# Keys of each head by VectorE's block transpose from a second load of the context, in place of TensorE transposes

## The diff under test

The context is loaded a second time into `keys`, by four DMAs per batch, each a quarter of the columns (128 floats, 512 bytes to a row) into 32 partitions. VectorE then transposes 32x32 blocks straight into `k_t`, both pairs, two instructions of 128x512 per batch. For this a head's number is split the other way round (`h = hl * G + g`), so queries, the last context row, the value columns and the rows of the output weights are taken in that order. TensorE's context transposes and both copies go, and the PSUM bank they used becomes a fourth stage bank; the transposed queries become a stage of their own. Steps of many stages, and the order of the first loads, are moved as well.

```diff
+ SELF, SOFT, SOFT_EXP, SOFT_SUM, SOFT_SCALE, SOFT_TURN, SOFT_PLACE, AV, OUT, X2, SCALE3, TURN3, GATE, CHOOSE, RANK,
+ QUERIES) = (
+    -4, -1, -5, 0, 0, 5, 3, 5, 5, 5, 11, 15, 16, 20, 23, 19, 40, 40, 47, 47, 48, 51, 54, 57, 55, 60, 82, 87, 91, 96, 110, 120, 122, -46)
-SCORE_AT = (0, 4)
-TURN_C_AT = (2, 7)
+SCORE_AT = (0, 5)
+KEYS_AT = (1, 6)
+KEYS_LOAD_AT = 6
 TURN_P_AT = (5, 10)
-ATTEND_AT = (10, 15)
+ATTEND_AT = (8, 16)
...
+    keys = [sbx(f"keys{i}", [P, C2, P // HD, G, HD]) for i in range(2)]
...
-    prob_bank, context_bank, att_bank, banks = psum[0], psum[1], psum[2], psum[3:6]
+    prob_bank, att_bank, banks = psum[0], psum[1], psum[2:6]
...
+        def load_keys(b):
+            until.wait_ge(keys_turned, 2 * (b - 2) + 2)
+            for hl in range(HL):
+                src = ins["ctx_1024"][b, 0:C2 * P, hl * G * HD:(hl + 1) * G * HD].rearrange("(n j c) d -> j c n d", j=HD, c=C2)
+                dst = keys[b % 2][hl * HD:(hl + 1) * HD, :, :, :, :].rearrange("p c n g d -> p c n (g d)")
+                sp.dma_start(dst, src).then_inc(keys_loaded[b % 2], 16)
...
-        load_context(0)
+        load_keys(0)
         sp.dma_start(last_rows[0:B, :], ins["ctx_1024"][:, J - 1, :]).then_inc(last_loaded, 16)
-        load_context(1)
         load_weight(staged_b[:, :, 0:DQ], "L0_attn_Wd_q_w", staged_b_loaded)
         load_weight(staged_b[:, :, DQ:2 * DQ], "L0_attn_Wd_kv_w", staged_b_loaded)
+        load_keys(1)
+        load_context(0)
...
             if k == 2 and 1 <= b and b + 3 < B:
                 load_context(b + 3)
+            if k == KEYS_LOAD_AT and b + 2 < B:
+                load_keys(b + 2)
...
-        def turn_context(b, pair):
...
-                    done = pe.transpose(context_bank[:, at:at + P], context[b % 4][:, c, g * P:(g + 1) * P], ident)
-            done.then_inc(context_turned, 1)
...
-                        place, at = hl ^ g, g * P + bl * S
-                        done = pe.matmul(att_bank[hl * HD:(hl + 1) * HD, at:at + S], context[b % 4][:, c, g * P + hl * HD:g * P + (hl + 1) * HD],
+                        place, at, h = hl ^ g, g * P + bl * S, hl * G + g
+                        done = pe.matmul(att_bank[hl * HD:(hl + 1) * HD, at:at + S], context[b % 4][:, c, h * HD:(h + 1) * HD],
...
-        def move_keys(b, pair):
-            until.wait_ge(context_turned, 2 * b + pair + 1)
+        def turn_keys(b, pair):
+            until.wait_ge(keys_loaded[b % 2], 16 * HL * (b // 2 + 1))
             if b:
                 until.wait_ge(scored, 2 * b - 1 + pair)
-            dve.tensor_copy(k_t[pair][:, :, 0:C2 * P], context_bank[:, :].rearrange("p (g n) -> p g n", g=2)).then_inc(k_moved[pair], 1)
+            src = keys[b % 2][:, :, :, :, :].rearrange("p c n g d -> p (c n) g d")[:, :, 2 * pair:2 * pair + 2, :]
+            dst = k_t[pair][:, :, 0:C2 * P].rearrange("p g (n j) -> p n g j", j=HD)
+            dve.transpose(dst, src).then_inc(keys_turned, 1)
```

More of the change, by code:

```diff
@@ L38 @@
 (INVERT, PLACE_LAST, PLACE_INV, X_BIAS, SPREAD, SPREAD_INV, ATT, ATT_INV, ATT_HI, ATT_LO, XOUT, X1, SCALE1, TURN1, QKV, OUT_BIAS, TURN_Q, TURN_K,
- SELF, SOFT, SOFT_EXP, SOFT_SUM, SOFT_SCALE, SOFT_TURN, SOFT_PLACE, AV, OUT, X2, SCALE3, TURN3, GATE, CHOOSE, RANK) = (
-    -7, -1, -5, 3, 0, 4, 2, 4, 8, 5, 10, 14, 15, 19, 23, 25, 34, 39, 43, 45, 47, 49, 49, 55, 55, 60, 83, 87, 87, 96, 110, 113, 119)
-MEASURE_X, SCALE_X = 2 * STEPS + 6, 2 * STEPS + 10
+ SELF, SOFT, SOFT_EXP, SOFT_SUM, SOFT_SCALE, SOFT_TURN, SOFT_PLACE, AV, OUT, X2, SCALE3, TURN3, GATE, CHOOSE, RANK,
+ QUERIES) = (
+    -4, -1, -5, 0, 0, 5, 3, 5, 5, 5, 11, 15, 16, 20, 23, 19, 40, 40, 47, 47, 48, 51, 54, 57, 55, 60, 82, 87, 91, 96, 110, 120, 122, -46)
+MEASURE_X, SCALE_X = 2 * STEPS + 2, 2 * STEPS + 14
 LAST_STEP = TILE * T + RANK + 2
-SCORE_AT = (0, 4)
-TURN_C_AT = (2, 7)
+SCORE_AT = (0, 5)
+KEYS_AT = (1, 6)
+KEYS_LOAD_AT = 6
 TURN_P_AT = (5, 10)
-ATTEND_AT = (10, 15)
-KEEP_AT = (4, 10)
-QUERIES_AT = 10
-DVE_KEYS = (1,)
+ATTEND_AT = (8, 16)
+KEEP_AT = (0, 6)
 DVE_PROB = (0,)
@@ L74 @@
          + [("k", c) for c in range(G)] + [("v", c) for c in range(G)] + [("bias", i) for i in range(4)])
-UNIT_AT = [2, 3, 4, 6, 8, 10, 11, 13, 14, 15, 16, 17, 18, 20, 22, 23, 25, 27, 29, 31, 33, 35, 36, 37, 39]
+UNIT_AT = (2, 4, 5, 6, 8, 9, 10, 11, 12, 13, 14, 15, 16, 17, 19, 24, 27, 29, 30, 33, 34, 35, 37, 38, 39)
 CUTS = ([("q", c) for c in range(G)] + [("rot", 0)] + [("xout", c) for c in range(G)] + [("k", 0), ("rot", 1)] + [("k", c) for c in range(1, G)]
         + [("v", c) for c in range(G)] + [("out", c) for c in range(G)])
-ROT_K_AT, TABLES_AT, BIAS_END_AT, OUT_CUT_AT, ZERO_AT = 21, 14, 42, 44, 60
+ROT_K_AT = 18
+TABLES_AT, BIAS_END_AT, OUT_CUT_AT, ZERO_AT = 14, 42, 44, 60
 def constant_table():
@@ L193, in program @@
     w_lo = {n: sba(f"{n}_lo", [P, G, w], F32R) for n, w in widths}
-    x_tile = [sba(f"x_tile{i}", [P, D]) for i in range(4)]
+    x_pair = sba("x_pair", [P, 2, D])
+    x_tile = [sba(f"x_tile{i}", [P, D]) for i in range(2)] + [x_pair[:, i, :] for i in range(2)]
     norm_x, norm_w, norm3 = (sba(n, [P, D]) for n in ("norm_x", "norm_w", "norm3"))
@@ L232, in program @@
     rot_q, rot_k = sba("rot_q", [P, 2, 2, ROPE]), sba("rot_k", [P, G, 2, ROPE])
-    down = [sbx("down0", [P, 2, D]), late[:, 4:6, :]]
+    down = [x_pair, late[:, 4:6, :]]
     staged_c, staged_d = sbx("staged_c", [P, G, D]), late[:, 0:4, :]
@@ L243, in program, with by_head, by_group @@
     psum = [ctx.enter_context(nc.psum_tensor(f"bank{i}", [P, 512], F32)) for i in range(6)]
-    prob_bank, context_bank, att_bank, banks = psum[0], psum[1], psum[2], psum[3:6]
+    prob_bank, att_bank, banks = psum[0], psum[1], psum[2:6]
+    def by_head(t_):
+        return t_.rearrange("p (q g d) -> p q g d", q=HL, g=G)
+    def by_group(t_):
+        return t_.rearrange("p (g q d) -> p q g d", q=HL, g=G)
     def grid4(t_):
@@ L274, in program @@
     queries_turned, queries_placed = signal("queries_turned"), signal("queries_placed")
-    context_turned, scored, prob_turned, attended = (signal(n) for n in ("context_turned", "scored", "prob_turned", "attended"))
-    k_moved, prob_moved = ([signal(f"{n}{i}") for i in range(2)] for n in ("k_moved", "prob_moved"))
+    keys_turned, scored, prob_turned, attended = (signal(n) for n in ("keys_turned", "scored", "prob_turned", "attended"))
+    keys_loaded, prob_moved = ([signal(f"{n}{i}") for i in range(2)] for n in ("keys_loaded", "prob_moved"))
     k_last_moved = signal("k_last_moved")
@@ L313, in emptied_unit @@
         return {"down": down_moved, "k": k_summed, "bias": bias_moved}[kind], c + 1
-    bank_of = {"spread": 0, "xout": 1, "norm": 2, "qkv0": 0, "qkv2": 0, "out": 0, "inv": 1, "gate": 1, "av": 1, "qkv1": 1, "q": 1, "k": 1, "norm3": 2, "rank": 2, "qkv3": 2, "self": 2}
-    step_of = {"spread": SPREAD, "inv": SPREAD_INV, "xout": XOUT, "norm": TURN1, "qkv0": QKV, "qkv1": QKV + 4, "qkv2": QKV + 8, "qkv3": QKV + 12,
+    bank_of = {"queries": 1, "spread": 1, "xout": 0, "norm": 2, "qkv0": 2, "qkv2": 0, "out": 0, "inv": 2, "gate": 1, "av": 3, "qkv1": 3, "q": 3, "k": 2, "norm3": 3, "rank": 1, "qkv3": 2, "self": 3}
+    step_of = {"queries": QUERIES, "spread": SPREAD, "inv": SPREAD_INV, "xout": XOUT, "norm": TURN1, "qkv0": QKV, "qkv1": QKV + 4, "qkv2": QKV + 8, "qkv3": QKV + 12,
                "q": TURN_Q, "k": TURN_K, "self": SELF, "av": AV, "out": OUT, "norm3": TURN3, "gate": GATE, "rank": RANK}
-    emptied = {"spread": spread_used, "inv": att_used, "xout": x1_made, "norm": norm_lo, "q": q2_moved, "self": soft_shifted, "av": self_lo,
+    emptied = {"queries": queries_placed, "spread": spread_used, "inv": att_used, "xout": x1_made, "norm": norm_lo, "q": q2_moved, "self": soft_shifted, "av": self_lo,
                "out": x2_made, "norm3": x3_moved, "gate": gate_used, "rank": rank_used}
@@ L343, in load_context @@
             sp.dma_start(context[b % 4][:, :, :], src).then_inc(context_loaded[b % 4], 16)
+        def load_keys(b):
[4 more added lines that the diff above has]
+                sp.dma_start(dst, src).then_inc(keys_loaded[b % 2], 16)
         def load_x(t):
+            if t >= 2:
+                until.wait_ge(unit_done, UNITS.index(("rot", 0)) + 1)
             if t >= 4:
@@ L355, in sync_program @@
         sp.dma_start(consts[:, :], ins["const"][:, 0:kept_columns]).then_inc(const_loaded, 16)
-        load_context(0)
+        load_keys(0)
         sp.dma_start(last_rows[0:B, :], ins["ctx_1024"][:, J - 1, :]).then_inc(last_loaded, 16)
-        load_context(1)
         load_weight(staged_b[:, :, 0:DQ], "L0_attn_Wd_q_w", staged_b_loaded)
         load_weight(staged_b[:, :, DQ:2 * DQ], "L0_attn_Wd_kv_w", staged_b_loaded)
+        load_keys(1)
+        load_context(0)
         load_weight(staged_c[:, 2:4, :], "L0_attn_Wq_r_w", staged_c_loaded)
         load_weight(staged_c[:, 0:2, :], "L0_attn_Wu_q_w", staged_c_loaded)
-        load_context(2)
+        load_context(1)
         load_weight(staged_a[:, :, :], "L0_xattn_W_out", staged_a_loaded)
```

(80 more changed lines are left out.)

## The program it belongs to

```python
q = x.reshape(b, i, heads, d).transpose(0, 2, 1, 3)        # x already layer-normed; 16 heads of 32
k = context.reshape(b, j, heads, d).transpose(0, 2, 1, 3)  # 257 rows of context
v = k
attn = softmax(einsum("bhid,bhjd->bhij", q, k) * d ** -0.5)
out = einsum("bhij,bhjd->bhid", attn, v)
x = x + out.transpose(0, 2, 1, 3).reshape(b, i, dm) @ W_out.T + b_out
```

## The kernel as it stood

| | |
|---|---|
| median of 3 runs | 945.68 us (943.44 to 948.03) |
| profiled execution | 948.28 us, span 946.1 us |
| TensorE matmul busy | 853.3 us (90%), 11224 instructions |
| TensorE weight loads | 644.3 us (68%) |
| VectorE | 523.7 us (55%) |
| ScalarE | 436.3 us (46%) |
| GpSimd | 314.5 us (33%) |
| DMA | 40074 packets, 85.40 MB |
| chain that ended last, by engine | PE 72%, DVE 9%, ACT 8%, issue 6%, POOL 3% |

### One profiled run, no edit

One profiled execution on the slowest core, in us unless ns is written; L12 is line 12 of the kernel. 1 busy time (PEld: TensorE's weight loads), 2 busy tenths in 40 slices (PEclk: granted clock), 3 DMA queues, 4 the chain that ended last, 5 costly groups with the idle time before them and its releaser, 6 DMA issues.

```text
span 946.1 us, 27317 instructions
## 1 busy us (share of the span) xinstructions
PE 853.3 (90%) x11224; PEld 644.3 (68%) x11224; DVE 523.7 (55%) x1127; ACT 436.3 (46%) x1083; POOL 314.5 (33%) x661
## 2 busy tenths in 40 slices
PE   5997989999999999999999999999976459999998
PEld 3554767767686776868777686777765347777775
DVE  2565456565656656566665656656543343554552
ACT  2444455555645555464555646455532123343332
POOL 2022323233332323232332423233231045666553
PEclk9998999999999999999999999999987569999999
DMA  9512121112212112122212212211050189433330
GB/s 316 185 47 58 46 78 60 58 60 78 69 58 80 57 58 84 55 69 70 68 58 66 82 54 65 77 58 58 2 189 12 42 280 387 130 94 99 111 93 3
DMA packets 40074, 85.40 MB, mean 90 GB/s; under 512 B 9230, under 2 KB 10510, under 8 KB 39952
## 3 DMA queue, kind: packets, MB, share of 16 engines
q1 hardware_dynamic: 34048, 71.58, 23.1%
q0 software_dynamic: 3680, 10.23, 3.2%
q10 hardware_dynamic: 2224, 1.86, 0.7%
HBM read 75.27 MB, written 10.22 MB: 90 GB/s over the span
## 4 chain that ended last, share of the span: by engine, by line
PE 72%; DVE 9%; ACT 8%; issue 6%; POOL 3%; ACTq 1%; DMA 0%; DVEq 0%; POOLq 0%
PE bank L414 9%; PE scores L1351 9%; PE bank L1366 8%; PE bank L416 7%; PE bank L415 7%; PE scores L459 6%; PE bank L472 4%; PE bank L447 4%; PE bank L408 3%; PE bank L485 3%; ACT soft_block L764 3%; ACT prob L717 2%; DVE negmax L919 2%; POOL operand_lo L1156 2%; PE bank L623 2%
## 5 line engine op out<-in xcount | busy, mean ns | idle before, releaser
L717 ACT ACTIVATE prob<-scores,negmax 128x257 f32<-128x257 f32 x256 | 119.3, 472 | 161.9 <-DVE negmax L919 160.9
L919 DVE TENSOR_REDUCE negmax<-scores 128x2 f32<-128x514 f32 x128 | 88.2, 689 | 151.4 <-PE scores L459 151.4
L414 PE MATMUL bank<-qkv_hi,operand_hi 128*128 128x396 f32 x256 | 103.0, 402 | 0.0
L1351 PEld LDWEIGHTS scores<-rows_t,w 128*128 128x128 f32 x736 | 87.7, 196 | 11.6 <-issue 10.5
L415 PE MATMUL bank<-qkv_lo,operand_hi 128*128 128x396 f32 x256 | 88.9, 347 | 0.0
L416 PE MATMUL bank<-qkv_hi,operand_lo 128*128 128x396 f32 x256 | 88.8, 347 | 0.0
L459 PE MATMUL scores<-k_t,q_t 32*32 32x257 f32 x2048 | 86.9, 395 | 1.9 <-ACT prob L717 0.5
L1351 PE MATMUL scores<-rows_t,w 128*128 128x128 f32 x736 | 87.9, 279 | 0.7 <-ACT rows_t L1389 0.7
L447 PE MATMUL bank<-consts,context 128*128 128x128 f32 x512 | 79.7, 279 | 4.5 <-ACT k_t L702 4.4
L1366 PE MATMUL bank<-w_all,hidden 128*128 x184 | 82.8, 592 | 0.0
L472 PE MATMUL bank<-consts,prob 128*128 128x128 f32 x512 | 81.1, 281 | 0.0
(11 more groups left out here) (211 smaller groups left out, 1744.0 us busy)
## 6 DMA issues: line engine op xcount, KB each, us to landing
context<-in_ctx SPq DMA_DIRECT2D x64, 512.0 KB, 3.8
w_all<-in_L_ffn_W SPq DMA_DIRECT2D x16, 1024.0 KB, 8.3
b<-in_L_ffn_b SPq DMA_DIRECT2D x23, 256.0 KB
x_tile<-in_x SPq DMA_DIRECT2D x16, 256.0 KB, 3.8
x_scratch<-x_tile SPq DMA_DIRECT2D x16, 256.0 KB, 2.0
soft_block<-in_L_xattn_W_out SPq DMA_DIRECT2D x1, 1024.0 KB, 12.1
late<-in_L_attn_Wk_r_w SPq DMA_DIRECT2D x1, 1024.0 KB, 14.4
soft_block<-in_L_attn_Wo_w SPq DMA_DIRECT2D x1, 1024.0 KB, 5.1
```

Of the source, the lines that this page charges most:

```text
L414: pe.matmul(to, op_hi[op][:, c, :], w_hi[name][:, c, columns], start=(c == 0), stop=False)
L717: act.activation(prob[pair][:, gg, :], scores[:, gg, 0:J], ACT.Exp, bias=negmax[b % 2][:, g:g + 1], accum_out=sums[t % 2][:, g, bl:bl + 1] ...
L919: dve.tensor_reduce(negmax[b % 2][:, 2 * pair:2 * pair + 2], scores[:, :, 0:J], AX.X, ALU.max, negate=True).then_inc(maxed, 1)
L1351: done = pe.matmul(scores[:, m // 2, (m % 2) * P:(m % 2 + 1) * P], w1[h * G + k][:, m * P:(m + 1) * P], rows_t[h][:, k, :], start=(k == 0) ...
```

## Forecast, written ahead of the run

The prediction took TensorE to bound the kernel where the change acts; 945.7 - 55 (transposes) + 6 (VectorE) + 4 (start) = 901, less perhaps 9 for dropped waits and the fourth bank, gave 892 us, range 868 to 925.

## Measured

The edit saved 4.0% of the run time.

The changed kernel takes 907.9 us (median of 4 runs, 904.5 to 909.5) against 944.6 us for the kernel before on the same chip: ratio 0.960, 95% interval 0.956 to 0.964, a gain of 36.7 us. The profiled execution has a span of 906.5 us.

What follows compares the result with a forecast made beforehand.

Steps and rivals of the forecast that it cites:

- TensorE bounds the stages, and 55 us come off it, nearly all on the path: Stages between 265 and 660 us: TensorE 95% busy; removing 128 groups of context transposes at 0.43 us saves 55 us.
- VectorE's added work costs 6 us: Chain of score maxima: TensorE may wait where a key transpose precedes a maximum, 0.1 us per batch of 64, 6 us.
- the bad case: VectorE's busy sum: 653 us if block transposes went at what the prediction called twice the copy's rate, instead of 567 us.
- The second load has room in the middle: Middle stretch, DMA: the second load adds 33.5 MB in 512-byte rows; the queue uses 19% of the engines, leaving room.
- The rival way: Key loads: slow 512-byte rows delay VectorE's maxima, a batch takes 0.3 us longer, ending near 965 us; slower had chance 0.08.
- The start costs 4 us: Start: DMA engines already 82% busy; two batches of keys push the weights back by 4 us, all charged.
- The dropped waits and the fourth bank give back 9 us: Stage banks: dropped waits for the single context bank and the fourth stage bank give back perhaps 9 us.

## Looking back

### Why the prediction was right in its direction and wrong in several of its steps

The time was forecast as 892 us, range 868 to 925; it was 907.9, a gain of 36.7 us of the 53.7 forecast. The way to it was largely another one, and that the time fell inside the range is in good part luck: two large errors in the sum nearly cancel.

**Main cause of the measured outcome.** Without its context transposes TensorE is busy 4.4 us less in each tile of four batches (39.1 to 34.75), and the new order of steps with the fourth stage bank lets 2.85 us of that through: a tile takes 38.15 instead of 41.0 us, and with 12 such tiles this is 34 us of the gain. In the old order none of it comes through. With the context loaded twice and transposed by VectorE, but with the old steps and three stage banks, the kernel took 945.5 us (ratio to before 1.001, 0.998 to 1.004) and a tile 40.9 us: TensorE was idle 2.0 us more per tile than before the change, and busy 2.25 us longer than in the changed kernel for the same matmuls.

Most of those 2.25 us are the clock. Between 265 and 450 us the granted clock is 1.00 in the changed kernel and 0.96 with the old order, where once in each tile it drops from 2.4 to 1.2 GHz behind a pause (0.66 in the five microseconds behind 8 us in which TensorE was busy 5.72); the missing 0.34 of 5 us are 1.7 us per tile. Two runs bear this out in the old order. With VectorE's key work taken out, the clock stayed at 1.00 and the kernel took 917.6 us, with TensorE's busy time 1.9 us shorter per tile and its idle time only 0.1 us. With useless products put into the pause, the clock also stayed at 1.00, and 3.35 us of added work raised the busy time by 1.45 us only, though the time stayed at 943.7 us. The Trainium skill, TensorE: Matmul & The Clock Gate, section "HAM oscillation — how this bites in real kernels", describes a kernel whose TensorE falls to the lower clock again in every round of its loop. The old order shows that here, once per tile; but there one long wait for a DMA stands before each fall, and here it was several short ones, none in the pause above 1.01 us.

Steps and banks have to come together. The new banks with the old steps took 968.1 us, the new steps with three stage banks 943.3 us, both together 907.9 us. In the two mixed kernels TensorE waited up to 2.1 us at a time for a stage bank that another stage still held, and was idle 5.7 and 5.5 us per tile against 3.4; there idle time is the larger loss and the clock (0.98) the smaller. What the new steps would do for the kernel before, which still has its transposes, was not run. So how the 36.7 us divide between the exchange and the order is not shown, only that the exchange gains nothing in the old order.

Point by point:

- *TensorE bounds the stages, and 55 us come off it, nearly all on the path.* The removed work was under-priced and its worth over-rated. TensorE's busy time per tile fell by 4.4 us (39.1 to 34.75), more than the 3.4 us priced (eight groups of four transposes at 0.43 us). But in the kernel before, with three of four context transposes simply left out, 3.1 us less work per tile made a tile only 1.35 us shorter, 923.8 us in all: TensorE's idle time rose from 1.9 to 3.6 us. A 95% busy engine was not the only pace: over half of the removed work had filled time in which TensorE would otherwise have waited. In the changed kernel it was a third (1.55 of 4.4 us). This step failed.
- *VectorE's added work costs 6 us.* The price of one block transpose was right: 707 ns against the copy's 671, and 562.7 us busy in all against 567 forecast. (The 653 us named as the bad case are the sum at twice the copy's time, not at twice its rate.) Its cost depends on the order. In the changed kernel, with half of the key transposes taken out, the time was 906.3 us, 1.6 us less, which is within the scatter of the runs; in the old order, with each cut to one block, it was 917.6 instead of 945.5 us, 28 us less. The 6 us fit neither.
- *The second load has room in the middle.* Right. Its share of the DMA engines rose from 0.20 to 0.50, and VectorE waited 42.5 us for keys, but with the second load left out from the third batch on the kernel took 908.4 us, the same. The rival way, in which late keys make the kernel slower, fell with it: the waits came where VectorE would otherwise have waited for scores.
- *The start costs 4 us.* The right size, slightly low: the first eight batches took 1.2 us longer where two steady tiles gain 5.7, some 7 us, of which the earlier first maximum (11.3 instead of 12.7 us) gives back 1.4. One reason in the trace: the load of the rotary query weights is issued at 9.48 us instead of 4.38, and TensorE waits 6.27 us for what GpSimd makes of them. How the start's cost divides was not tried.
- *The dropped waits and the fourth bank give back 9 us.* This is the term that was mis-sized most: with the exchange made, order and bank are worth 945.5 - 907.9 = 37.6 us. I read the moved steps as a detail beside the transposes, and without a row on the clock within a tile I had no term for it.

So the sum before that last term, 901 us, stood for a kernel that takes 945.5 us; two errors, 44 us one way and 29 us the other, left the forecast 16 us short.

### What to carry to other kernels

Before taking work off an engine that is 95% busy, ask which chain runs behind that work: here over half of what was removed came back as idle time in the kernel before (923.8 us where 41 us less of TensorE's work, by my estimate, promised 904), and a third in the changed one. When work moves between engines, price the order and the buffers with it, and try the exchange with the old order and the new one: the kernel with the exchange took 945.5 us in the old and 907.9 us in the new. And read the granted clock within one round of the loop, not only its mean; 0.96 instead of 1.00 was a pause and then a stretch at half speed in every tile, 1.7 us of 40.9.

### What the runs showed that I had not expected

- The clock of a single core's TensorE fell in a stage where it was 90% busy (167.35 of 185 us), with no single wait in the pause above 1.01 us. A pause with 5.72 us busy of 8 was followed by a fall, one with 5.87 of 8 and, in the changed kernel, one with 6.11 of 8 were not:

```profile
425.00:433.00 8.00, 6.11 (x79) 4.55 (x77) 6.39 (x11) 4.87 (x13) 3.02 (x7) 1.00 0.51 133
433.00:438.00 5.00, 3.88 (x123) 2.83 (x123) 3.65 (x7) 4.09 (x9) 2.09 (x6) 1.00 0.65 201
```

  So about 1.2 us of VectorE's work per batch, taken out in the old order, moved the kernel by 28 us, mostly through TensorE's clock. What exactly tips it stays open.
- A 128x128 product of two float32 tiles took 0.22 us of TensorE's cadence (3.35 us for 15), twice a transpose of the same block (0.43 us for four in the timeline of the kernel before).
- The second load has rows of 512 bytes and doubled the bytes of the queue in 265 to 450 us (11.80 to 22.92 MB), while its share of the engines rose from 19.0 to 49.3%: 1.6% per MB before, 2.7% per MB for what was added. In the steady stages it still cost no time: without it a tile took the same 38.15 us.
